# One-hots of a column pair by comparing two tensors, stored alternately

### What does this kernel compute?

```python
def _gcn_conv(x, W, b, src, dst, num_nodes):
    h = x @ W
    deg = jax.ops.segment_sum(jnp.ones(src.shape[0], dtype=h.dtype), dst, num_segments=num_nodes)
    dinv = jnp.where(deg > 0, jax.lax.rsqrt(deg), 0.0)
    norm = dinv[src] * dinv[dst]
    msg = h[src] * norm[:, None]
    out = jax.ops.segment_sum(msg, dst, num_segments=num_nodes)
    return out + b
...
edge_index = jnp.stack([src, dst])
x = x + _L0_gnn_ref(_layernorm(x, axis=-1), edge_index, ...)
x = x + _L0_ffn_ref(_layernorm(x, axis=-1)[None], ..., L0_ffn_edge_index)[0]
```

### Which lines change?

The one-hots of two neighbouring columns are made by one tensor_tensor that compares a tile number stored twice (tile2) with the pair of values, cast once to f16 (hi16); the two results lie alternately, so the matmuls read their moving operand with a stride of two. One iota more and one cast more are issued ahead of it. Slots, in columns, stay four.

```diff
--- before.py
+++ after.py
@@ -137,7 +137,9 @@
             lo = base[:, 2 * TMAX:2 * TMAX + 2 * n * P].bitcast(F16).rearrange("p (k j n) -> p k j n", k=4, j=n)
             return hi, lo
 
-        g1.oh_hi = R[:, 9 * TMAX:11 * TMAX].bitcast(F16).rearrange("p (k t) -> p k t", k=4)
+        g1.oh_hi = R[:, 9 * TMAX:11 * TMAX].bitcast(F16).rearrange("p (k t c) -> p k t c", k=2, c=2)
+        tile2 = R[:, 11 * TMAX:11 * TMAX + g1.NT].bitcast(F16).rearrange("p (t c) -> p t c", c=2)
+        assert 11 * TMAX + g1.NT <= ACCF and XPE % 4 == 0 and g1.T + XPE <= 2 * TMAX
         g1.lo3 = UN[:, 0:6 * 1024].bitcast(F16).rearrange("p (h q n t) -> p h q n t", h=2, q=3, t=CB)
         assert 11 * TMAX <= ACCF and P * CB == 2048
         msg = [UN[:, at + k * D:at + (k + 1) * D] for at in (0, 4096) for k in range(G)]
@@ -180,6 +182,8 @@
         aT = tiles[:, 3 * U * D:4 * U * D].rearrange("p (u k n) -> p u k n", u=U, k=KC)
 
         g2.oh_hi, g2.oh_lo = onehot_slots(tiles[:, U * D:4 * U * D], 3)
+
+        g1.cmp, g2.cmp = R[:, 9 * TMAX:10 * TMAX].bitcast(F16), g2.oh_hi[:, 0, :]
 
         big = tiles[:, 0:2 * NBP * HE].rearrange("p (j t n) -> p j t n", j=2, t=NBP)
         v8 = tiles[:, 2 * NBP * HE:2 * NBP * HE + NBP * 8].rearrange("p (t n) -> p t n", n=8)
@@ -308,7 +312,7 @@
 
         assert RT * 3 + 2 == EXPERTS * PER and NBIN % 4 == 1
         width = lambda c: 512 if c < UNITS - 1 else P
-        NCONST, NLOADS = 13, 12
+        NCONST, NLOADS = 14, 12
         CH = ROWS // 512
 
 
@@ -456,7 +460,9 @@
             pool.memset(Z[:, :, :], 1.0).then_inc(s_const, 1)
             pool.memset(xt[:, :, :], 0.0).then_inc(s_const, 1)
             pool.memset(dinv[:, :], 1.0).then_inc(s_const, 1)
-            pool.wait_ge(s_const, 10)
+            pool.iota(tile2, [[1, g1.NT], [0, 2]], base=0, channel_multiplier=0,
+                      allow_small_or_imprecise_dtypes=True).then_inc(s_const, 1)
+            pool.wait_ge(s_const, 11)
 
             pool.affine_select(out=ident[:, :], in_=ones[:, :], compare_op=ALU.is_equal, fill=0.0,
                                base=0, pattern=[[-1, P]], channel_multiplier=1).then_inc(s_const, 1)
@@ -592,10 +598,10 @@
 
             def place_first(col):
                 b, k = col // CB, col % CB
-                pe.wait_ge(g1.s_oh, col + 1)
+                pe.wait_ge(g1.s_oh, col // 2 + 1)
                 pe.wait_ge(g1.s_ab, (col + 1) * 2)
                 for bank, at, w, j in products(g1):
-                    last = mm(PS[bank][:, 0:w], g1.lo3[0:g1.EP, b % 2, j, :, k], g1.oh_hi[0:g1.EP, col % 4, at:at + w],
+                    last = mm(PS[bank][:, 0:w], g1.lo3[0:g1.EP, b % 2, j, :, k], g1.oh_hi[0:g1.EP, col // 2 % 2, at:at + w, col % 2],
                               start=False, stop=False)
                 last.then_inc(g1.s_pl, 1)
 
@@ -610,7 +616,7 @@
 
                 pe.wait_ge(g.s_cmp, 1)
                 for c, (at, w) in enumerate(g.chunks):
-                    last = mm(PS[c][0:1, 0:w], onesf16[0:NBIN, 0:1], g.oh_hi[0:NBIN, 0, at:at + w],
+                    last = mm(PS[c][0:1, 0:w], onesf16[0:NBIN, 0:1], g.cmp[0:NBIN, at:at + w],
                               start=True, stop=True)
                 last.then_inc(g.s_row, 1)
 
@@ -1102,7 +1108,7 @@
                     ch.step(v.tensor_copy(zd[:, :, 2], dp))
                 ch.step(v.tensor_tensor(bn[:, 4, nb], bn[:, 1, nb], ident[:, nb], ALU.mult))
                 ch.step(v.reduce_sum(bn[:, 5, 0:1], bn[:, 4, nb], axis=AX.X))
-                v.tensor_scalar(g.oh_hi[0:NBIN, 0, 0:g.NT], iota16[0:NBIN, 0:g.NT], bn[0:NBIN, 5, 0:1], None,
+                v.tensor_scalar(g.cmp[0:NBIN, 0:g.NT], iota16[0:NBIN, 0:g.NT], bn[0:NBIN, 5, 0:1], None,
                                 ALU.is_ge).then_inc(g.s_cmp, 1)
                 vec.wait_ge(g.s_row, 1)
                 for c, (at, w) in enumerate(g.chunks):
@@ -1229,6 +1235,8 @@
             ch.inc(v.tensor_scalar(n(1), n(1), float(g1.NT * P), None, ALU.min))
             ch.inc(v.scalar_tensor_tensor(n(5), f(2), 2048.0, f(3), ALU.mult, ALU.add))
             ch.inc(v.tensor_copy(lo16, f(6)))
+            hi16 = g1.tmp(4, F16)[0:g1.EP, g1.T:g1.T + XPE]
+            ch.inc(v.tensor_copy(hi16, f(7)[:, 0:XPE]))
             ch.step(v.tensor_copy(dl16, f(0)))
             vec.sem_inc(s_scat, 1)
 
@@ -1250,10 +1258,13 @@
                                 ALU.is_equal).then_inc(s_dg, 1)
 
             def high(col):
+                if col % 2:
+                    return
                 if col >= 4:
-                    vec.wait_ge(g1.s_pl, col - 3)
-                v.tensor_scalar(g1.oh_hi[0:g1.EP, col % 4, 0:g1.NT], iota16[0:g1.EP, 0:g1.NT],
-                                f(7)[:, col:col + 1], None, ALU.is_equal).then_inc(g1.s_oh, 1)
+                    vec.wait_ge(g1.s_pl, col - 2)
+                v.tensor_tensor(g1.oh_hi[0:g1.EP, col // 2 % 2, 0:g1.NT, :], tile2[0:g1.EP],
+                                hi16[:, col:col + 2].unsqueeze(1).to_broadcast([g1.EP, g1.NT, 2]),
+                                ALU.is_equal).then_inc(g1.s_oh, 1)
 
             raw(0)
             batches = XPE // CB
```

### What did one profiled run look like?

How to read it: one execution, slowest core, us unless ns; L and a number is a source line. 1 busy time by engine, 2 the same in 40 slices (tenths; PEclk the granted TensorE clock), 3 DMA queues, 4 the chain that set the end, 5 groups by cost and what they waited for, 6 DMA issues and landing times.

```text
span 7429.1 us, 90575 instructions
## 1 busy us (share of the span) xinstructions
PE 4260.5 (57%) x23613; PEld 2923.8 (39%) x23613; DVE 3822.6 (51%) x8993; ACT 1658.0 (22%) x4313; POOL 3622.7 (49%) x3366
## 2 busy tenths in 40 slices
PE   0057745777777767777776311101101999999770
PEld 0046643444444444444443200000000666666660
DVE  7787753556665526656665500000000677777666
ACT  0067732222222222222221100000000222222220
POOL 0068871666666416666664277777776000000440
PEclk9987767999999859999997555555555999999555
DMA  0000002222332313232233411111111111111225
GB/s 20 0 1 2 2 4 87 84 86 85 85 87 85 68 48 86 85 86 85 84 86 78 105 11 9 9 11 10 10 10 7 45 49 48 46 51 48 97 89 208
DMA packets 262451, 407.83 MB, mean 55 GB/s; under 512 B 79487, under 2 KB 178388, under 8 KB 262220
## 3 DMA queue, kind: packets, MB, share of 16 engines
q0 software_dynamic: 129984, 236.74, 14.4%
q1 hardware_dynamic: 82160, 122.18, 5.2%
q10 hardware_dynamic: 50076, 46.01, 1.8%
HBM read 343.44 MB, written 60.79 MB: 54 GB/s over the span
## 4 chain that ended last, share of the span: by engine, by line
PE 37%; issue 23%; another core or an unknown queue 11%; DVE 10%; POOL 8%; DVEq 6%; DMA 2%; ACT 2%; SPq 0%; ACTq 0%; POOLq 0%
PE ps L589 9%; POOL gcn_scattered L474 8%; PE ps L650 7%; PE ps L730 4%; PE ps L717 4%; DVEq L1175 3%; PE ps L704 3%; PE ps L702 3%; PE ps L635 3%; DVE big L1205 3%; PE ps L774 2%; PE ps L766 2%; DVE big L1048 1%; DVE node_tiles L1067 1%
## 5 line engine op out<-in xcount | busy, mean ns | idle before, releaser
L483 POOL DMA_INDIRECT phase<-gcn_table,gcn_tables x1664 | 1721.4, 1035 | 1194.3 <-issue 425.4
L1347 DVE TENSOR_REDUCE red<-ps 128x4 f32<-128x512 f32 x1072 | 727.6, 686 | 1694.3 <-remote 886.1
L589 PE MATMUL ps<-node_tiles 128*128 128x358 f16 (+1 forms) x6144 | 1224.2, 339 | 376.2 <-ACT node_tiles L800 270.2
L529 POOL DMA_INDIRECT big<-gat_table,gat_tables x1072 | 1105.6, 1031 | 368.6 <-issue 368.6
L650 PE MATMUL ps<-phase 128*128 128x256 f32 x3328 | 1003.3, 409 | 274.1 <-DVE big L1205 223.7
L702 PE MATMUL ps<-z_t,mask_matrix 122*128 122x512 bf16 x1072 | 425.7, 397 | 1262.2 <-issue 1059.9
L800 ACT ACTIVATE node_tiles<-node_tiles,big 128x128 f16<-128x128 f16 x2048 | 710.1, 394 | 1842.0 <-DVE node_tiles L1067 1479.0
L1205 DVE TENSOR_TENSOR big<-big,ps 128x256 f32 x1664 | 694.0, 417 | 823.7 <-PE ps L650 521.0
L589 PEld LDWEIGHTS ps<-node_tiles 128*128 128x128 f16 x6144 | 615.7, 104 | 879.7 <-ACT node_tiles L800 346.9
L474 POOL DMA_INDIRECT gcn_scattered<-big x416 | 574.9, 1382 | 527.8 <-issue 527.8
L650 PEld LDWEIGHTS ps<-phase 128*128 128x128 f32 x3328 | 626.6, 204 | 463.0 <-DVE big L1205 228.3
(11 more groups left out here) (232 smaller groups left out, 4344.4 us busy)
## 6 DMA issues: line engine op xcount, KB each, us to landing
phase<-gcn_table,gcn_tables POOLq DMA_INDIRECT x1664
expert_out<-phase ACTq DMA_DIRECT2D x196, 128.0 KB
phase<-expert_out SPq DMA_DIRECT2D x49, 512.0 KB, 5.2
phase<-ffn_in_t SPq DMA_DIRECT2D x48, 512.0 KB
phase<-gat_dlo_rows SPq DMA_DIRECT2D x34, 512.0 KB, 3.7
big<-gat_table,gat_tables POOLq DMA_INDIRECT x1072
big<-gat_dlo_rows SPq DMA_DIRECT2D x33, 512.0 KB, 3.6
gcn_table<-big ACTq DMA_DIRECT2D x26, 512.0 KB, 2.9
```

The source lines that it names most:

```text
L483: pool.indirect_dma_start(out=msg[t % RING], out_offset=None, in_=table[:, :], in_offset=bass.IndirectOffsetOnAxis(ap=g.idx[:, t:t + 1], a ...
L529: pool.indirect_dma_start(out=gat_rows[:, t, :], out_offset=None, in_=TR[:, :], in_offset=bass.IndirectOffsetOnAxis(ap=g2.idx[:, t:t + 1], ...
L589: last = mm(PS[b][:, 0:w], g.oh_lo[0:g.EP, k, j, :], g.oh_hi[0:g.EP, k, at:at + w], start=False, stop=False)
L1347: v.tensor_reduce(red[:, k, :], PS[5 + t % 3][:, :].rearrange("p (h n) -> p h n", h=HEADS), AX.X, ALU.max).then_inc(a_r, 1)
```

### What were the times without the change?

| what | value |
| --- | --- |
| median time | 7428.52 us |
| the profiled execution: time / span | 7430.68 us / 7429.1 us |
| busy PE / DVE / ACT / POOL | 4260.5 / 3822.6 / 1658.0 / 3622.7 us |
| tile one-hots of the first placement (L1255, DVE) | 384, first start 411.6 us, last start 1033.2 us |
| placement matmuls (L598, PE) | 2304, first start 412.5 us, last start 1035.8 us |
| scatters (L474, POOL) | 416, first start 408.7 us, last start 1108.9 us |
| DVE / POOL busy between 412 and 1036 us | 491.92 / 512.46 us |
| granted TensorE clock between 412 and 1036 us | 0.76 |

### What was predicted before the run?

GpSimd's indirect scatters were taken to end the first placement's stage. Comparisons delaying them 58 us, less 22 us for old one-hots, gave 36 us at most, taken as 25: 7,453 us, range 7,430 to 7,484.

### Did it help?

The kernel now needs 1.1% more time.

The changed kernel takes 7508.35 us (median of 6 runs, 7505.24 to 7512.05), the kernel before took 7427.54 us beside it: a ratio of 1.011 with an interval of 1.0097 to 1.0123. The profiled execution has a span of 7510.3 us, 81.2 us more than the 7429.1 of before.

A forecast was written before the change was run, and what follows sets the result against it.

The forecast's parts named there:

- the scatters and neither VectorE nor TensorE set the end: First placement, 412 to 1036 us: GpSimd's scatters run until 1110.1 us, then VectorE waits 59.94 us for the load behind them.
- The duration of the comparison: VectorE in the placement: 1,664 elements, scaled from 1.22 us for 2,048, take about 1.0 us.
- The rule: GpSimd in the placement: a scatter starting while a VectorE operation runs ends about 1.05 us after that operation's end.
- the placement stretches some 20 us: First placement: it may stretch some 20 us, as TensorE gets columns in pairs.
- the slack: End of the first placement: 60 us that VectorE spends waiting, within which the placement's stretch was to stay.
- The collisions' price for the new comparisons: Scatters in the placement: each of 192 comparisons meets one 0.6 times, delaying it 0.5 us on average, 58 us.
- the 25 that were added to the time: Whole kernel: of a surplus of 36 us at most in scatter delay, 25 us were taken.
- the old one-hots' price: Scatters in the placement before the change: 0.26 x 0.22 x 384 = 22 us of delay behind the one-hots.
- scatters fall into step: Placement: scatters fall into step behind operations and part moves past the placement, so 25 us instead of 36.
- an even spread of starts: Placement: a scatter starts every 1.7 us, giving 0.6 meetings per comparison and, by the same sum, 22 us for one-hots.
- The surplus: Scatters in the placement: delay by the new comparisons beyond that of the old one-hots, 36 us at most.
- absorbed by the wait for the edge lists: Ahead of the placement: the longer iota costs nothing, hidden in the wait for the edge lists.

### Why was the prediction wrong?

Forecast were 7,453 us, 25 more than before, and a range up to 7,484; the changed kernel took 7508.35, 81 more.

**The main cause.** The new comparison is one VectorE instruction of 1.02 us that reads two tensors from SBUF. GpSimd issues 416 indirect scatters beside it, and they set the end of the stage. A scatter that starts inside such an instruction is held: it ends 1.04 to 1.07 us after the instruction, where an undisturbed one takes 1.175 us in all. In the changed kernel 143 scatters start inside one and 142 are delayed, 64.8 us in all, where the short one-hots (median 0.44 us) had cost them 7.0. With the same comparison cut into two instructions of 832 elements, and nothing else changed, the time was that of the kernel before (ratio 0.9997, 0.9988 to 1.0007) and the delay 5.9 us. All 416 scatters together were delayed by 86.1 us before, 156.4 after the change and 88.0 with the halves.

**What was right.** That the scatters and neither VectorE nor TensorE set the end: VectorE's idle time ahead of the load grew from 60 to 104 us. The duration of the comparison (about 1.0 us forecast, 1.022 measured). The rule that a scatter which starts while a VectorE operation runs ends about 1.05 us after that operation's end, as far as the new comparisons go (1.04 to 1.07). That the placement stretches some 20 us and stays inside the slack: from the first one-hot's start to the last one's it took 646.9 us, 25 more than before. The collisions' price for the new comparisons, 58 us forecast and 64.8 measured, came out close in part by luck: 115 collisions at 0.5 us were forecast, 143 starts at 0.45 us measured.

**The step that failed** is the one from those 58 us to the 25 that were added to the time: 22 us were taken off as the old one-hots' price, 11 more because scatters fall into step, and nothing was put in for the scans or for the start.

- The old one-hots were taken to cost 22 us by an even spread of starts; they cost 7.0. Starts are not spread evenly: a scatter that was held starts again about 1.35 us behind the operation that held it, so starts keep a pattern with the operations. In the kernel before, 70 of the 97 that started inside a one-hot did so 0.21 to 0.26 us ahead of its end, where little is left to wait for, and 30 started within 0.13 us in front of one. The surplus was 57.8 us, above the 36 that were called the most.
- The falling into step worked the other way. VectorE also runs a scan of 2.35 us 49 times, and each delays a scatter: 46 of the 49, released by the comparison just before, now start 0.92 us into the scan and lose about 1.24 us, where before most delayed ones came 1.3 to 1.5 us into it and lost 0.65 to 0.84. This term, 16.5 us (59.1 against 42.6), was not in the sum at all. About 5 of the 16.5 us also showed in the trace with the old short one-hots made two at a time (47.8).
- The iota was said to be absorbed by the wait for the edge lists. It took 9.16 us, VectorE's wait for the edge lists had been 3.66 us, and VectorE began 5.5 us late; the first scatter started 5.8 us late.

With these three the sum is 57.8 + 16.5 + 5.8 - 4.0 (less delay behind all else) = 76.1 us, of the 81.2 in the span; the last 5.1 us lie behind the scatters and are left unexplained.

**What the rule lacked.** As the prediction put it, any VectorE operation that is running holds a scatter off. A one-hot made by the form of tensor_scalar that also writes a sum, 1.07 us long but with one tensor read, held none: 230 scatters started inside one and lost 0.8 us together. So it is length and kind. The kind isn't told by the number of tensors read alone: the short one-hots of before read one tensor too, and 70 of the 97 scatters that started inside one were delayed. The Trainium skill has this in SBUF — State Buffer, section Who interferes with whom: an instruction of VectorE with two inputs in SBUF contends with one of GpSimd that reads SBUF, one with a single input outside the two-port modes does not, and whichever issues first keeps the shared ports. This case's traces agree in all three, with 142 of 143 delayed, 230 with 0.8 us, and a cast of 0.23 us that took 9.16 us when an iota had started 0.07 us before it. The cast and the short one-hots have a single tensor input, so for them the rule needs a two-port mode, which no trace here names.

**What was ruled out.** That TensorE gets its columns in pairs: with the old short one-hots made two at a time the time was unchanged (ratio 1.0003). That the comparison of two tensors is dear in itself: with one such comparison of 832 elements per column, 0.588 us each, the ratio was 1.0 (0.999 to 1.0009) and the delay behind them 11.0 us. The matmuls' stride of two: it was still there when the comparison was cut in halves and the loss was gone. **What stays open** is why halves cost almost nothing and not half: 70 scatters then start within 0.13 us ahead of a half, 49 of them in the last 0.15 us of the other half, where they lose next to nothing. Why the starts gather there the trace does not explain, so another kernel can't count on it. The late start's price wasn't separated in a run either, only read from the timelines.

### What carries over to other kernels?

Where GpSimd's indirect DMAs are what a stage waits for, count a VectorE instruction by how long one of it keeps GpSimd out, not by VectorE's busy time: here the same 1,664 comparisons in one instruction instead of two cost 1.1% of the kernel, though VectorE was 13 us less busy with them (192.3 against 205.4 us). Keep such instructions short, or use a form that holds nothing, as the tensor_scalar that also writes a sum did here, even if it takes twice as long, as long as VectorE has idle time to pay with (here it had slightly too little: the ratio was 1.0017). And look at the phase: such DMAs fall into step with what releases them, so an even spread of their starts misprices both ends of a comparison.

### What did the runs show of the hardware that was not expected?

- An iota's time went with its innermost run: 1,664 numbers in runs of two took 9.16 us, 2,048 in runs of sixteen 2.46 us, 1,088 in one run 1.03 us.
- A cast of VectorE that started 0.07 us behind that iota took 9.16 us instead of 0.23.
- A comparison with an innermost run of two nearly kept its rate: 1.022 us for 1,664 elements, 0.588 for 832, beside 1.22 for 2,048 with runs of sixteen.
- A one-hot that reads two tensors held scatters off but was never itself held for long (1.014 to 1.061 us), while the short one-hot of before took 0.417 to 0.866 us. All 110 that took over 0.5 us started 0.34 to 0.69 us before a scatter's end, and none of the other 274 started there (the one at 1030.72 took 0.85 us, 0.67 us before the end of the scatter of 1030.21).
- A scatter that started in the first 0.05 us of a scan of 2.35 us was not held by it: there were 24 in the kernel before, and none lost over 0.02 us. The changed kernel's comparisons did hold scatters that started 0.02 us into them, for 0.87 us or more.
